# The cosine's product of a rotary embedding is kept in its PSUM bank, and VectorE adds both rotated halves there

## The edit

The cosine's product is written back into the projection's own bank. Both sums then read that bank and `turned`, and both are made by VectorE, in all 32 slots; GpSimd's `add_keys` is gone. The bank is released to `claim` by the sum (`q_ready`, `k_ready`) and no longer by the cosine's product (`cos_done`).

```diff
                     elif kind == "proj":
-                        pe.wait_ge(cos_done, 2 * old[1] + old[2] + 1)
+                        pe.wait_ge((q_ready, k_ready)[old[2]], old[1] + 1)
...
             def cosine(u, m):
                 dve.wait_ge(halves_copied, 2 * u + m + 1)
-                wait_for(dve, (q_ready, k_ready)[m], u)
-                v.tensor_tensor(straight[m][:, :, :], bank_of(("proj", u, m))[:, :].rearrange("p (b t) -> p b t", b=GB),
-                                rope_cos[m].unsqueeze(1).to_broadcast([P, GB, T]), ALU.mult).then_inc(cos_done, 1)
+                bank = bank_of(("proj", u, m))[:, :].rearrange("p (b t) -> p b t", b=GB)
+                v.tensor_tensor(bank, bank, rope_cos[m].unsqueeze(1).to_broadcast([P, GB, T]), ALU.mult
+                                ).then_inc(cos_done, 1)

             def add_rotated(u, m):
-                dst = (q_t, k_t)[m][u % 2]
                 dve.wait_ge(turned_ready, 2 * u + m + 1)
                 dve.wait_ge(cos_done, 2 * u + m + 1)
                 wait_for(dve, scores_ready, u - 1)
-                v.tensor_tensor(dst[:, :, :], straight[m][:, :, :], turned[m][:, :, :], ALU.add
+                dst = (q_t, k_t)[m][u % 2]
+                v.tensor_tensor(flat(dst), bank_of(("proj", u, m))[:, :], flat(turned[m]), ALU.add
                                 ).then_inc((q_ready, k_ready)[m], 1)
...
-                if s < PHASE:
-                    add_rotated(s, 1)
-                    if n + 1 < PAIRS and not odd:
-                        sum_weights(WK, n + 1)
+                add_rotated(s, 1)
+                if s < PHASE and n + 1 < PAIRS and not odd:
+                    sum_weights(WK, n + 1)
...
-            def add_keys(u):
-                pool.wait_ge(turned_ready, 2 * u + 2)
-                pool.wait_ge(cos_done, 2 * u + 2)
-                pool.wait_ge(scores_ready, u - 1)
-                gp.tensor_tensor(k_t[u % 2][:, :, :], straight[1][:, :, :], turned[1][:, :, :], ALU.add
-                                 ).then_inc(k_ready, 1)
...
-                if s >= PHASE:
-                    add_keys(s)
-                elif odd:
+                if s < PHASE and odd:
                     low_weights(WO, n)
```

## The program it belongs to

```python
def _apply_rope(x, cos, sin):
    half = x.shape[-1] // 2
    x1, x2 = (x[..., :half], x[..., half:])
    rotated = jnp.concatenate([-x2, x1], axis=-1)
    return x * cos[None, None] + rotated * sin[None, None]
...
Q = _apply_rope(Q, cos, sin)
K = _apply_rope(K, cos, sin)
scores = jnp.einsum('bhqd,bhkd->bhqk', Q, K) / math.sqrt(DH)
```

## Baseline

| what | value |
|---|---|
| median of 3 runs | 427.94 us |
| the profiled execution | 425.97 us, its span 424.2 us |
| busy, share of the span | PE 91%, DVE 71%, POOL 66%, ACT 60% |
| chain that ended last | PE 58%, DVE 11%, POOL 9%, issue 8%, ACT 4% |
| PE busy in 20 to 172 us, 172 to 305 us, 305 to 424 us | 145.28 of 152, 126.89 of 133, 97.15 of 119 us |
| POOL busy in the same stretches | 107.41, 112.42, 53.03 us |
| sum of the keys by POOL (L1359), 172 to 305 us | 14 times, 1,613 ns each |
| sum of the queries by DVE (L973), 172 to 305 us | 14 times, 1,277 ns each |
| DVE subtract that reads one PSUM and one SBUF operand (L957, 128x512) | 691 ns |

### Profiler output for the unedited kernel

The page is one execution under the profiler, slowest core; times in us unless marked ns, Lnnn a source line. Parts: engine busy times, 40 slices in busy tenths (PEclk is TensorE's granted clock), DMA queues, the critical chain, the costliest instruction groups (busy, mean ns, idle before and its releaser), DMA issues.

```text
span 424.2 us, 7470 instructions
## 1 busy us (share of the span) xinstructions
PE 385.0 (91%) x2532; PEld 348.5 (82%) x2532; DVE 300.0 (71%) x491; ACT 254.7 (60%) x634; POOL 279.3 (66%) x234
## 2 busy tenths in 40 slices
PE   9685999999999999999999898899978989589993
PEld 8574999999999998999988797798867878487882
DVE  1769687777878965586756587787873789857334
ACT  4465677777677757776766865797652267112220
POOL 3277658687586767869877799889940349932331
PEclk9999799999999999999999999899999999999997
DMA  8946263645641000325262534251100000000101
GB/s 270 315 158 242 76 241 121 248 152 191 243 148 65 22 1 29 109 82 190 69 193 53 176 98 149 62 187 38 49 2 0 2 1 1 2 0 2 49 2 49
DMA packets 13861, 43.34 MB, mean 102 GB/s; under 512 B 1600, under 2 KB 5568, under 8 KB 12288
## 3 DMA queue, kind: packets, MB, share of 16 engines
q1 hardware_dynamic: 11264, 29.63, 20.3%
q0 software_dynamic: 1728, 12.58, 9.2%
q10 hardware_dynamic: 832, 0.66, 0.5%
HBM read 29.23 MB, written 13.63 MB: 101 GB/s over the span
## 4 chain that ended last, share of the span: by engine, by line
PE 58%; DVE 11%; POOL 9%; issue 8%; ACT 4%; POOLq 0%; DVEq 0%; ACTq 0%
PE ring L362 10%; PE ring L364 10%; PE ring L363 10%; PE to_bank L485 5%; PE s_bank L468 4%; PE wo_bank L362 3%; PE wo_bank L363 3%; PE wo_bank L364 3%; PE to_bank L477 2%; DVE straight L963 2%; PE ring L410 1%; POOL unit_bufs L1370 1%; POOL coef L1387 1%; PE s_bank L465 1%; DVE stats L1033 1%
## 5 line engine op out<-in xcount | busy, mean ns | idle before, releaser
L1351 POOL TENSOR_TENSOR turned<-turned,cst 128x512 f32<-128x512 f32 x64 | 83.9, 1321 | 27.9 <-ACT turned L681 27.2
L963 DVE TENSOR_TENSOR straight<-ring,cst 128x512 f32<-128x512 f32 x64 | 43.8, 684 | 37.2 <-ACT turned L681 37.2
L362 PE MATMUL ring<-xt_hi,wset 128*128 128x512 f32 x128 | 52.4, 409 | 2.9 <-DVE early L980 1.2
L1370 POOL TENSOR_TENSOR unit_bufs<-unit_bufs,row_inv 128x512 f32<-128x512 f32 x32 | 33.3, 1040 | 30.3 <-DVE row_inv L1015 30.3
L364 PE MATMUL ring<-xt_hi,wset 128*128 128x512 f32 x128 | 50.8, 397 | 0.0
L363 PE MATMUL ring<-xt_lo,wset 128*128 128x512 f32 x128 | 50.7, 396 | 0.0
L702 ACT ACTIVATE unit_bufs<-s_bank,neg_max 128x128 f32<-128x128 f32 x128 | 45.2, 371 | 8.8 <-DVE neg_max L1008 8.8
L973 DVE TENSOR_TENSOR unit_bufs<-straight,turned 128x512 f32<-128x512 f32 x48 | 48.2, 1007 | 2.6 <-POOL turned L1351 2.6
L680 ACT ACTIVATE turned<-ring 64x512 f32<-64x512 f32 x64 | 38.1, 596 | 14.2 <-PE ring L364 13.3
L1365 POOL TENSOR_TENSOR wset<-early,wset 128x512 fp32r<-128x512 f32 x31 | 43.8, 1424 | 3.1 <-ACT wset L694 3.1
L362 PE MATMUL ring<-wset,xt_hi 128*128 128x256 f32 x128 | 37.2, 291 | 7.7 <-DVE straight L963 4.3
(11 more groups left out here) (200 smaller groups left out, 1099.8 us busy)
## 6 DMA issues: line engine op xcount, KB each, us to landing
stash<-wset SPq DMA_DIRECT2D x6, 1536.0 KB, 5.8
wset<-stash POOLq DMA_DIRECT2D x6, 1536.0 KB, 7.9
early<-in_w_qkv_dram SPq DMA_DIRECT2D x8, 512.0 KB, 3.8
stash<-wset SPq DMA_DIRECT2D x6, 512.0 KB, 2.9
wset<-stash POOLq DMA_DIRECT2D x6, 512.0 KB, 4.3
early<-in_w_qkv_dram SPq DMA_DIRECT2D x8, 256.0 KB, 3.5
early<-in_w_o_dram SPq DMA_DIRECT2D x8, 256.0 KB, 2.7
early<-in_lora_b_dram SPq DMA_DIRECT2D x9, 192.0 KB, 2.6
```

Of the source, the lines that this page charges most:

```text
L362: pe.matmul(dst, lh, rh, start=first, stop=False, skip_group_check=True)
L963: v.tensor_tensor(straight[m][:, :, :], bank_of(("proj", u, m))[:, :].rearrange("p (b t) -> p b t", b=GB), rope_cos[m].unsqueeze(1).to_bro ...
L1351: gp.tensor_tensor(turned[m][:, :, :], turned[m][:, :, :], rope_sin[m].unsqueeze(1).to_broadcast([P, GB, T]), ALU.mult).then_inc(turned_re ...
```

## On the chip

Run time stayed within half a per cent, down by 0.4%.

The change makes the kernel faster: the median is 424.67 us against 426.64 us before (20 runs of each), a ratio of 0.996 with a 95% interval of 0.9942 to 0.9977, or 1.0 to 2.5 us. Forecast were 428.8 us and a slower kernel. The forecast started from 427.94 us, the median of three runs; that of twenty is 1.3 us lower, so part of the distance is the starting point. The direction is not.

What follows compares the result with a forecast made beforehand. TensorE was taken to bound the kernel from about 41 to 220 us, then to wait now and then until 310 us. Terms 1.9 + 0.5 + 0.5 - 2.0 = +0.9 us gave 428.8 us, range 425.7 to 430.8 us.

Steps and rivals of the forecast that it cites:

- VectorE's sums get cheaper, but the extra sum of the keys about uses that up: On VectorE: sums no longer read two SBUF operands, but the added keys' sum about cancels that; no term in the forecast.
- GpSimd's shorter list gives 2.0 us: Second half: GpSimd loses a sum a slot, and 2.0 us of TensorE's 5.3 us of waits go away.
- The normalisation then waits for the reciprocal behind VectorE's sum of the keys: GpSimd's next step waits for VectorE's later reciprocal, so only some tenths of a us come through in a slot.
- TensorE starts 1.9 us later in slot 2, and keeps the delay: Slot 2: the bank is released after the queries' sum, so TensorE starts about 1.9 us later and stays late.
- Nearly a tie in the other even slots, 0.5 us: First half's other even slots: the bank's hand-over is nearly a tie, up to 0.1 us in each of six, 0.5 us.
- late banks of the keys in the second half, 0.5 us: The scan's slots: the keys' bank may come late for the next projection, another 0.5 us in all.
- The other way that the prediction named: Strongest opposite case: GpSimd's shorter list removes all 5.3 us of waits, 427.9 + 2.9 - 5.3 = 425.5 us.

## Afterwards

### Why the prediction was wrong

The main cause of the measured gain: VectorE's sum of the queries no longer reads two SBUF operands beside GpSimd's product, and it stands ahead of the spline's work on VectorE's list. The lengths of slots below run from ScalarE's first copy of the queries in one slot to that in another, in one profile of each kernel. With the queries' sum alone reading its bank, in the second half only, the kernel's ratio to the kernel before was 0.994 (0.992 to 0.996), and slots 15 to 30 took 149.33 instead of 151.06 us, 1.73 of the 2.45 us that the whole change brings there. The sum took 684 instead of 1,231 ns on average from 220 to 310 us. GpSimd's sum of the keys, which stayed where it was in that kernel, got shorter with it (1,286 instead of 1,609 ns), and its share in the 1.73 us is not separated.

- **VectorE's sums get cheaper, but the extra sum of the keys about uses that up: the step that failed.** The prediction put this term at nothing. As a balance of busy time it is nearly right: from 220 to 310 us the sums took 11.1 us in 9 instructions before, and 12.3 us in 18 after. But it balanced times and not places. The queries' sum stands ahead of three steps that end in what TensorE waits for: VectorE's choice of the spline's piece (COPY_PREDICATED), ScalarE's copy of it, and VectorE's low part (`fw_lo`). The keys' sum stands behind the choice of the piece. The two timelines of VectorE in slot 26 show it (start us, us, engine, line, operation), before:

```profile
259.05 1.75 DVE L973 TENSOR_TENSOR unit_bufs<-straight,turned 128x512 f32<-128x512 f32 x1 [0.85 <-POOL turned L1351]
260.73 0.41 DVE L996 COPY_PREDICATED ring<-second,ring 128x256 f32<-128x256 int32 x1
261.06 0.16 DVE L1015 RECIPROCAL row_inv<-row_sum 128x4 f32<-128x4 f32 x1
261.59 0.42 DVE L957 TENSOR_TENSOR fw_lo<-ring,fw_hi 128x256 fp32r<-128x256 f32 x1 [0.37 <-ACT fw_hi L733]
```

  and after:

```profile
259.61 0.69 DVE L972 TENSOR_TENSOR unit_bufs<-ring,turned 128x512 f32<-128x512 f32 x1 [0.86 <-POOL turned L1349]
260.22 0.42 DVE L995 COPY_PREDICATED ring<-second,ring 128x256 f32<-128x256 int32 x1
260.84 0.69 DVE L972 TENSOR_TENSOR unit_bufs<-ring,turned 128x512 f32<-128x512 f32 x1 [0.20 <-POOL turned L1349]
261.45 0.17 DVE L1014 RECIPROCAL row_inv<-row_sum 128x4 f32<-128x4 f32 x1
261.54 0.39 DVE L957 TENSOR_TENSOR fw_lo<-ring,fw_hi 128x256 fp32r<-128x256 f32 x1
```

  The piece (COPY_PREDICATED) starts 1.68 us after the sum's start before, and 0.61 us after it with the change; ScalarE's copy of it runs while VectorE makes the keys' sum, so the low part finds it ready and starts 1.93 us after the sum's start, where it was 2.54 us before. TensorE's wait for the low part from 220 to 310 us fell from 3.3 to 1.3 us.
- **GpSimd's shorter list gives 2.0 us, so its sum of the keys is the source of the gain: wrong in the source.** With the keys' sum moved to VectorE but all operands left in SBUF, the ratio was 0.9999 (0.9975 to 1.0022), and slots 15 to 30 took 151.04 us, as before. Only beside sums that read banks did the move add 0.73 us, by the profiles. There TensorE's wait for GpSimd's part of the spline coefficients (`coef_lo`) is 1.8 us, against 2.9 us with the queries' sum alone from the bank and 3.5 us in two kernels whose second half is as long as before. The prediction counted 2.0 us for this wait, as the list of the kernel before is short of one; of 6.8 us of waits in all, not 5.3, the changed kernel keeps 3.1 us and adds 1.1 us for the sums.
- **The normalisation then waits for the reciprocal behind VectorE's sum of the keys: right.** In slot 26 of the changed kernel GpSimd is idle for 0.89 us until the reciprocal. With the reciprocal put ahead of that sum, slots 15 to 30 took another 1.42 us less.
- **TensorE starts 1.9 us later in slot 2, and keeps the delay: right, nearly in size.** In three profiles with the late release the products for the values start 1.8 us later on average than in three with the early one, at the same granted clock (0.62 to 0.66 from 41 to 50 us), and slot 3 starts 1.6 us later; between the kernel before and the changed one it is 1.35 us. Slots 3 to 14 take 103.1 us in all eight. With the first half changed alone the kernel was slower, 1.002 (1.0004 to 1.0035). With the early release put back in slots 0 and 2 alone the ratio was 0.9885 (0.9862 to 0.9907), but its profile had a clock of 1.00 in slot 2, and how much of that is the release stays open.
- **Nearly a tie in the other even slots, 0.5 us; late banks of the keys in the second half, 0.5 us.** The ties cost nothing, slots 3 to 14 being equal to 0.02 us. The waits for the sums in the second half came to 1.1 us from 220 to 310 us, inside the net gain there.

The forecast was +0.9 us, and the two profiles give +1.35 us up to slot 3, nothing in slots 3 to 14, -2.45 us in slots 15 to 30 and -0.30 us behind them, together -1.4 us: mostly a second half that gave 2.45 us net where 1.5 (2.0 less 0.5) were forecast, and a price of 1.35 us, not 2.4 (1.9 and 0.5), in the first half. The other way that the prediction named, GpSimd's shorter list taking out all of the waits for 425.5 us, is near the 424.67 us measured by luck: the kernel with that shorter list alone gained nothing.

### What to carry to other kernels

A long mean of a short instruction is a question: the queries' sum took 0.68 us in some places and 1.75 us in others, and what it ran beside was worth more than how often it ran. When work on one engine is both shortened and added to, do not net the two: ask which piece stands ahead of what another engine waits for. And a bank that is released by a later reader costs where that reader's engine is late already: here about 1.6 us by the profiles, once, in slot 2, nothing in slots 3 to 14, and 1.1 us of waits in the second half.

### What the runs showed of the hardware

VectorE's addition of two SBUF operands is held up by GpSimd's product of two SBUF operands (the sine): 1.76 us beside the product, 0.68 us alone, in one trace; from a PSUM bank and one SBUF operand the addition took 0.69 us in the same place beside the same product. The product's own mean did not change by this (1,390 ns before, 1,391 ns with the change, from 220 to 310 us). GpSimd's sum, too, took 1,609 ns beside VectorE's two-SBUF sum and 1,286 ns when that read the bank. The Trainium skill, "SBUF — State Buffer", section "Who interferes with whom", says that a VectorE instruction with two inputs in SBUF contends with a GpSimd instruction that reads SBUF, and one with at most one such input, outside the 2-port modes, does not. The traces agree, by these numbers. The Trainium skill, same page, section "Summary: rules for kernel authors", says that the second one to issue is blocked until the first finishes; the long sums, which end 0.55 us after the sine, agree with that.

Writing the cosine's product back to the bank that it is read from cost next to nothing: 693 ns on average over the span against 684 ns into SBUF.

TensorE's granted clock moved from profile to profile with the same code. From 41 to 50 us it was 0.63 in the kernel before, and 0.81 where only the second half was changed; the 29 listed matmuls from the start of the values to slot 3 took 7.01 and 5.78 us. In both, TensorE had just stood idle for 4.04 us.
